# Turning batch 0's context with TensorE instead of transposing DMAs in a cross-attention kernel's lead-in

## The edit

For batch 0, TensorE transposes the raw float32 context (eight 128x128 transposes a chunk) into two banks: banks 0 and 1 for chunk 1, banks 2 and 3 for all others. ScalarE copies the turned chunk twice, as FP16 to its place as the high part, and as float32 to a scratch tile; GpSimd subtracts one from the other to form the low part. VectorE forms the low part of the first step's keys by a subtraction, in place of the matmul with the negative identity and ScalarE's second copy. The first context chunk is loaded ahead of the query and key weights, and all loads of the context go through SyncE's queue, batch 1's directly behind. Batch 1's context is still split in the loop and turned by DMAs there.

```diff
+BY_PE = 8
+TURNED = ((2, 3), (0, 1))
...
             sp.dma_start(x_sb[:, :, :], x.rearrange("b (t p) c -> p (b t) c", p=P)).then_inc(s_x, 16)
+            sp.dma_start(*first_context(0)).then_inc(s_ctx[0], 16)
             load_wqk(0, 0)
-            for u in range(BY_SP):
+            for u in range(1, KCH):
                 sp.dma_start(*first_context(u)).then_inc(s_ctx[u], 16)
+            load_wv(0, 0)
+            load_wqk(1, ORDER[1][0])
...
-            turn_context(0, 0)
-            for u in range(1, KCH + 1):
-                if u < KCH:
-                    turn_context(u, 0)
-                turn_context(u - 1, 1)
-                if u == 3:
-                    load_wv(0, 0)
-                    load_wqk(1, ORDER[1][0])
             for u in range(KCH):
                 load_context(u)
...
+            def turn_first(j):
+
+                pe.wait_ge(s_ctx[j], 16)
+                if j >= 2:
+                    pe.wait_ge(s_hc, 1 if j == 2 else j)
+                for c in range(NC):
+                    for t in range(CS):
+                        mm = pe.transpose(ps[:, TURNED[j == 1][c], t * P:(t + 1) * P],
+                                          first_context(j)[0][:, t, c * P:(c + 1) * P], ident[:, :])
+                mm.then_inc(s_tn, 1)
...
-            def subtract_high(j):
-
-                pe.wait_ge(s_kh, j + 1)
-                pe.matmul(ps[:, (PV, PK)[j % 2], :], minus[:, :], k_p[:, 0, 0, 512 * j:512 * (j + 1)],
-                          start=False, stop=True, skip_group_check=True).then_inc(s_kn, 1)
...
             pe.wait_ge(s_const, 3)
+            turn_first(0)
             transposes_x()
+            turn_first(1)
             project_first_k(0, 0)
             pe.wait_ge(s_xc, NC)
             project_q(0, 0, 0)
             project_first_k(0, 1)
-            pe.wait_ge(s_const, 5)
+            turn_first(2)
             for j in range(KCH):
                 if j + 1 < KCH:
                     for part in range(2):
                         project_first_k(j + 1, part)
-                subtract_high(j)
+                if j + 3 < BY_PE:
+                    turn_first(j + 3)
+                if j == 0:
+                    pe.wait_ge(s_hc, 2)
                 maxima(2 * j, 0, 0)
                 maxima(2 * j + 1, 0, 0)
...
-            def take_low_k(j):
-                act.wait_ge(s_kn, j + 1)
-                nc.scalar.activation(k_p[:, 0, 1, 512 * j:512 * (j + 1)], ps[:, (PV, PK)[j % 2], :], ACT.Copy) \
-                    .then_inc(s_kl, 1)
+            def turned_first(j):
+                act.wait_ge(s_tn, j + 1)
+                turned = ps[:, TURNED[j == 1][0]:TURNED[j == 1][0] + 2, :]
+                nc.scalar.activation(ctx_hi[:, 0, j, :, :], turned, ACT.Copy)
+                at_least(act, s_lc, j - 1)
+                nc.scalar.activation(copies[:, j % 2, :, :], turned, ACT.Copy).then_inc(s_hc, 1)
...
             split_k(0, 0)
-            for u in range(BY_SP, KCH):
-                act.dma_start(*first_context(u)).then_inc(s_ctx[u], 16)
-                if u == BY_SP + 1:
-                    split_context_high(act, 0)
-            split_context_high(act, 1)
+            turned_first(0)
             act.wait_ge(s_xt, NC)
             for c in range(NC):
                 nc.scalar.activation(xnT[:, c, :], ps[:, MX + c, :], ACT.Copy).then_inc(s_xc, 1)
-            split_context_high(act, 2)
+            turned_first(1)
             take_q(0)
-            split_context_high(act, 3)
             for j in range(KCH):
                 take_k(j, 0, 0, (PV, PK)[j % 2])
-                if j >= 1:
-                    take_low_k(j - 1)
-                if j + LEAD < KCH:
-                    split_context_high(act, j + LEAD)
+                if j + 2 < BY_PE:
+                    turned_first(j + 2)
...
             take_q(0)
+            take_k(0, 0, 0, PV)
             for j in range(KCH):
                 maxima(2 * j, 0)
...
+                if j + 1 < BY_PE:
+                    take_k(j + 1, 0, 0, (PV, PK)[(j + 1) % 2])
                 maxima(2 * j + 1, 0)
...
-            for i in range(KCH + EARLY):
-                split_context_low(pool, nc.gpsimd, i)
+            for i in LOWS:
+                if i >= BY_PE:
+                    split_context_low(pool, nc.gpsimd, i)
+                else:
+                    pool.wait_ge(s_hc, i + 1)
+                    nc.gpsimd.tensor_tensor(ctx_lo[:, 0, i, :, :], copies[:, i % 2, :, :], ctx_hi[:, 0, i, :, :],
+                                            ALU.subtract).then_inc(s_lc, 1)
```

More of the change, by code:

```diff
@@ L63 @@
 EARLY = 0
-BY_SP = 3
+BY_PE = 8
+TURNED = ((2, 3), (0, 1))
+LOWS = tuple(range(KCH))
 SPLIT_AT = {g: (KCH + EARLY + g // 2, g % 2) for g in range(2 * (KCH - EARLY))}
@@ L125, in perceiver @@
         level = sb("level", [P, P], FP16)
-        minus = sb("minus", [P, P], FP16)
         spare = sb("spare", [P, TK * 2])
@@ L170, in perceiver @@
             .rearrange("p (n h q) -> p n h q", n=NP, h=2)
+        copies = psums[:, :, :, :, :].rearrange("p b k h q -> p b k (h q)")
         nat = spare[:, :].bitcast(FP16).rearrange("p (n i w) -> p n i w", n=NAT, i=2)
@@ L250, in perceiver @@
         s_xc = sem("s_xc")
+        s_tn = sem("s_tn")
+        s_hc = sem("s_hc")
+        s_lc = sem("s_lc")
         s_th = sem("s_th")
@@ L254, in perceiver @@
         s_dl = [sem(f"s_dl{i}") for i in range(NAT)]
-        s_kn = sem("s_kn")
         s_t2 = sem("s_t2")
@@ L375, in split_context_high @@
                 act.wait_ge(s_raw[u], 32)
-            if i >= NAT:
+            if i >= NAT + BY_PE:
                 act.wait_ge(s_dh[i % NAT], 16)
@@ L388, in split_context_low @@
             if 1 in halves:
-                eng.wait_ge(s_th, i + 1)
+                eng.wait_ge(s_th, i - BY_PE + 1)
             else:
                 eng.wait_ge(s_t2, i - KCH - EARLY + 1)
-            if i >= NAT:
+            if i >= NAT + BY_PE:
                 eng.wait_ge(s_dl[i % NAT], 16)
@@ L1291, in low_done @@
                     if i < KCH + EARLY:
-                        sp.wait_ge(s_tl, i + 1)
+                        sp.wait_ge(s_tl, i - BY_PE + 1)
                     else:
@@ L1298, in turn_context @@
                 else:
-                    sp.wait_ge(s_th, i + 1)
+                    sp.wait_ge(s_th, i - BY_PE + 1)
                     if b == 1 and u >= 1:
@@ L1376, in project_k @@
                 if n == FIRST1:
-                    pe.wait_ge(s_dh[j], 32)
-                    pe.wait_ge(s_dl[j], 32)
+                    pe.wait_ge(s_dh[j], 32 if j >= BY_PE else 16)
+                    pe.wait_ge(s_dl[j], 32 if j >= BY_PE else 16)
                 keys = slice(512 * j, 512 * (j + 1))
@@ L1384, in project_k @@
                 mm.then_inc(s_k, 1)
+            def turn_first(j):
[7 more added lines that the diff above has]
+                mm.then_inc(s_tn, 1)
             def project_first_k(j, part):
-                keys, bank = slice(512 * j, 512 * (j + 1)), (PV, PK)[j % 2]
+                bank = (PV, PK)[j % 2]
                 if part == 0:
@@ L1392, in project_first_k @@
                         pe.wait_ge(s_wkl, 1)
-                    pe.wait_ge(s_dh[j], 16)
+                    if j < BY_PE:
+                        pe.wait_ge(s_hc, j + 1)
+                    else:
+                        pe.wait_ge(s_dh[j], 16)
                     for w in (wk_hi, wk_lo):
@@ L1398, in project_first_k @@
                     return
-                pe.wait_ge(s_dl[j], 16)
+                if j < BY_PE:
+                    pe.wait_ge(s_lc, j + 1)
+                else:
+                    pe.wait_ge(s_dl[j], 16)
                 for c in range(NC):
@@ L1814, in _ @@
                     split_k(1, 1)
-            take_low_k(KCH - 1)
             take_q(1)
@@ L2018, in last_step @@
                     beside(2 * pair + 1)
-            nc.vector.memset(ps[:, ACC, 0:4 * AW], 0.0)
             nc.vector.memset(m_neg[:, :, :], 0.0).then_inc(s_mz, 1)
@@ L2059, in _ @@
             pool.wait_ge(s_const, 4)
-            nc.gpsimd.tensor_scalar(minus[:, :], ident[:, :], -1.0, None, ALU.mult).then_inc(s_const, 1)
             tail_constants(pool)
-            for i in range(KCH + EARLY):
-                split_context_low(pool, nc.gpsimd, i)
+            for i in LOWS:
+                if i >= BY_PE:
+                    split_context_low(pool, nc.gpsimd, i)
+                else:
+                    pool.wait_ge(s_hc, i + 1)
+                    nc.gpsimd.tensor_tensor(ctx_lo[:, 0, i, :, :], copies[:, i % 2, :, :], ctx_hi[:, 0, i, :, :],
+                                            ALU.subtract).then_inc(s_lc, 1)
             def step(n):
```

## What the kernel has to compute

```python
def _L0_xattn_ref(query, key, value, w_q, w_k, w_v, w_o):      # query (2, 256, 256), key = value = ctx (2, 4096, 256)
    q = (query @ w_q).reshape(B, Q, 16, 64).transpose(0, 2, 1, 3)
    k = (key @ w_k).reshape(B, Kl, 16, 64).transpose(0, 2, 1, 3)
    v = (value @ w_v).reshape(B, Kl, 16, 64).transpose(0, 2, 1, 3)
    attn = jax.nn.softmax(jnp.einsum('bhqd,bhkd->bhqk', q, k) * 64 ** -0.5, axis=-1)
    out = jnp.einsum('bhqk,bhkd->bhqd', attn, v)
    return out.transpose(0, 2, 1, 3).reshape(B, Q, 1024) @ w_o

x = x + _L0_xattn_ref(_layernorm(x), ctx_1024, ctx_1024, ...)
x = x + _L0_attn_ref(_layernorm(x), ...)     # 16 heads of 16, hyperbolic distance
x = x + _L0_ffn_ref(_layernorm(x), ...)      # one of 8 experts for each token
```

## The kernel as it stood

| what | value |
|---|---|
| time, median of 3 runs | 1125.2 us (1120.56 to 1126.07) |
| profiled execution: its own time, its span | 1122.71 us, 1121.0 us |
| TensorE matmuls busy | 1039.6 us (93%) |
| VectorE, ScalarE, GpSimd busy | 807.4, 791.6, 676.6 us |
| TensorE in the chain that ended last | 81% |
| TensorE busy from 8 to 16, 16 to 24, 24 to 32, 32 to 40 us | 1.94, 4.11, 6.32, 5.59 us of 8 |
| TensorE busy from 64 to 72 us (within the steps) | 7.95 us of 8 |

### Its profile

How to read it: one execution, slowest core, us unless ns; L and a number is a source line. 1 busy time by engine, 2 the same in 40 slices (tenths; PEclk the granted TensorE clock), 3 DMA queues, 4 the chain that set the end, 5 groups by cost and what they waited for, 6 DMA issues and landing times.

```text
span 1121.0 us, 36561 instructions
## 1 busy us (share of the span) xinstructions
PE 1039.6 (93%) x15373; PEld 775.5 (69%) x15373; DVE 807.4 (72%) x1056; ACT 791.6 (71%) x1452; POOL 676.6 (60%) x613
## 2 busy tenths in 40 slices
PE   3799999999999999999999999999999999766788
PEld 1376777777777777777777777777767777543466
DVE  2788887777777777777777777767777759457442
ACT  3587777777777777777777777777867756798754
POOL 5266666666666666666666666776654546735133
PEclk9999999999999999999999999999999999787699
DMA  8931320000000000000000000003000100000000
GB/s 238 257 74 35 63 55 7 16 7 17 7 17 6 17 8 16 7 17 7 16 7 17 8 16 7 17 7 120 6 3 7 51 28 3 2 1 1 1 1 20
DMA packets 59381, 33.83 MB, mean 30 GB/s; under 512 B 35643, under 2 KB 56147, under 8 KB 59219
## 3 DMA queue, kind: packets, MB, share of 16 engines
q1 hardware_dynamic: 58498, 28.87, 10.2%
q10 hardware_dynamic: 720, 2.62, 0.7%
HBM read 22.57 MB, written 0.52 MB: 21 GB/s over the span
## 4 chain that ended last, share of the span: by engine, by line
PE 81%; DVE 7%; issue 4%; ACT 3%; POOL 2%; DMA 2%; SPq 0%; ACTq 0%; POOLq 0%; DVEq 0%
PE ps L1420 15%; PE ps L1382 14%; PE ps L1502 13%; PE ps L1449 6%; PE ps L1548 5%; PE ps L1543 5%; PE ps L1546 5%; PE ps L1490 4%; PE ps L803 2%; PE ps L763 2%; POOL psums L2082 2%; PE ps L1481 1%; PE ps L1367 1%; PE ps L579 1%; DMA ctx_hi<-spare 1%
## 5 line engine op out<-in xcount | busy, mean ns | idle before, releaser
L2082 POOL TENSOR_TENSOR psums<-probs 128x512 f16<-128x512 f32 x512 | 590.1, 1174 | 328.2 <-ACT probs L1727 274.9
L1718 ACT ACTIVATE probs<-ps 128x512 f32<-128x512 f32 x512 | 279.7, 600 | 193.2 <-PE ps L1502 192.1
L1896 DVE TENSOR_REDUCE m_part<-ps 128x2 f32<-128x1024 f32 x256 | 312.7, 1224 | 139.5 <-PE ps L1449 138.1
L1727 ACT ACTIVATE probs<-probs 128x512 f16<-128x512 f32 x384 | 242.0, 632 | 0.3
L1502 PE MATMUL ps<-q_hi,k_p 64*128 64x256 f16 x2048 | 211.1, 269 | 0.0
L1543 PE MATMUL ps<-v_sb,probs 128*128 128x65 f16 x2048 | 205.3, 192 | 4.5 <-POOL psums L2082 4.4
L1546 PE MATMUL ps<-v_sb,probs 128*128 128x64 f16 x2048 | 205.2, 192 | 0.0
L1548 PE MATMUL ps<-v_sb,psums 128*128 128x65 f16 x2048 | 204.8, 194 | 0.0
L1543 PEld LDWEIGHTS ps<-v_sb,probs 128*128 128x128 f16 x2048 | 188.4, 98 | 19.6 <-POOL psums L2082 6.1
L1546 PEld LDWEIGHTS ps<-v_sb,probs 128*128 128x128 f16 x2048 | 188.0, 97 | 16.0
L1548 PEld LDWEIGHTS ps<-v_sb,psums 128*128 128x128 f16 x2048 | 188.1, 97 | 0.0
(11 more groups left out here) (246 smaller groups left out, 1670.7 us busy)
## 6 DMA issues: line engine op xcount, KB each, us to landing
ctx_hi<-in_L_ffn_W_dram SPq DMA_DIRECT2D x2, 2048.0 KB, 10.1
wqk_raw<-in_L_xattn_w_q_dram SPq DMA_DIRECT2D x16, 128.0 KB, 2.3
wqk_raw<-in_L_xattn_w_k_dram SPq DMA_DIRECT2D x16, 128.0 KB, 2.6
k_p<-in_ctx_dram ACTq DMA_DIRECT2D x4, 512.0 KB, 8.3
wv_raw<-in_L_xattn_w_v_dram SPq DMA_DIRECT2D x16, 128.0 KB, 2.4
wo_raw<-in_L_xattn_w_o_dram SPq DMA_DIRECT2D x16, 128.0 KB, 2.1
ctx_hi<-in_ctx_dram SPq DMA_DIRECT2D x7, 256.0 KB, 5.7
ctx_lo<-in_ctx_dram SPq DMA_DIRECT2D x7, 256.0 KB, 6.4
```

Source lines behind the costliest of these rows:

```text
L1718: nc.scalar.activation(p_raw[:, s:s + 2, h, :], ps[:, score_bank(n, pair, h), :].rearrange("p (k q) -> p k q", k=2), ACT.Exp, scale=XSCALE ...
L1727: nc.scalar.activation(p_hi[:, s % NP, :, :], p_raw[:, s % NX, :, :], ACT.Copy) \
L1896: nc.vector.tensor_reduce(m_part[:, j, t, :], ps[:, bank:bank + 2, :], AX.X, ALU.max) \
L2082: nc.gpsimd.tensor_tensor(p_lo[:, s % NP, :, :].rearrange("p h q -> p (h q)"), p_raw[:, s % NX, :, :].rearrange("p h q -> p (h q)"), p_hi[ ...
```

## Timing with the edit

About level: a run takes 0.4% less time than it did.

The changed kernel takes 1118.68 us (median of 22 runs, 1114.70 to 1122.04) against 1122.36 us before (22 runs, 1119.88 to 1126.40): ratio 0.996, 95% interval 0.9951 to 0.997. It is faster, by about 3.7 us. The ratios of this text are recorded estimates of their own with their intervals, not quotients of the two medians (1118.68 by 1122.36 is 0.9967).

What follows compares the result with a forecast made beforehand. Only the lead-in (52.80 of 1121.0 us) was to change: first maximum about 24 us, then a 25.5 to 27 us loop, tail unchanged; net 1 us saved or nothing, up to 3. Expected 1123.5 us, range 1118.5 to 1127.5.

Steps and rivals of the forecast that it cites:

- the first maximum at 24 us: Lead-in: the first maximum's reduction was put at about 24 us, against 26.91 before, not the full 8 us earlier.
- a loop of 25.5 to 27 us behind it: Lead-in, first to last maximum: 25.5 to 27 us, against 23.6 before, so ending at 49.5 to 51 us.
- an unchanged tail: Lead-in, behind the last maximum up to the main loop's start: claimed to stay as before.
- the change acts on the lead-in alone: Lead-in, ending at 52.80 us of 1121.0: the loop behind keeps its instructions, so the sum is its start's shift.
- the early row: TensorE's early turning in the lead-in: eight transposes, one context chunk, taken as 1.94 us.
- The late key weights: Start of the lead-in: key weights land about a microsecond later, and VectorE's split of them stands before the normalisation.
- The forecast's 25.3 us: VectorE in the lead-in's loop: eight chunks at 3.13 us (2.44 before) with two weight splits, about 25.3 us.
- The forecast's way to a slower kernel: Lead-in: turning stays at 1.94 + 2.2 us a chunk, last maximum near 54 us, time 1129 us.

## Looking back

### Why the prediction had the place right and its sum wrong

The main cause: turning batch 0's context on TensorE removes the wait for transposing DMAs ahead of the first keys, so that the first maximum's reduction starts at 21.93 us instead of 26.91. With turning on TensorE and the low key parts formed as before the kernel took 1117.56 us, ratio 0.994; with the low key parts moved to VectorE and the DMAs kept it took 1124.65, ratio 1.0017. The load order is no cause either: with the key weights loaded first again the changed kernel took 1118.0 us, 0.995 of before. One part is not separated: in each of the kernels that gained, all context loads stood on SyncE's queue, where before five of the eight went through ScalarE's, and no run undid that by itself. The trace of before speaks against it as the cause, since the first chunk had come through SyncE's queue there too and was ready to be turned at 9.49 us; the next 10.26 us were the transposing DMA's. But the loads on ScalarE's queue were among those in flight then, so a share of theirs in its delay is not ruled out.

The forecast added up three terms, and all three failed: the first maximum at 24 us, a loop of 25.5 to 27 us behind it, and an unchanged tail.

- Right: the change acts on the lead-in alone, and the gain stays within half a per cent. Span minus loop start is 1068.2 us in both profiles. The direction held. But 3.7 us were gained, where the sum gave 1 us or nothing and the stated 1123.5 us was 1.7 under 1125.2. That 1118.68 us lies just above the range's lower end of 1118.5 is in part luck: the range was set against 1125.2, the median of three runs, and over 22 runs the kernel before took 1122.36.
- Mis-sized: the first maximum, put at about 24 us. The forecast gave no sum for it; it priced four chunks turned ahead of it by the early row, 1.94 us each. It came at 21.93. The first chunk was turned while TensorE would have waited for the layer norm; busy from 10.77 us on, TensorE then reached its full pace, so that the third and fourth chunk took 1.04 and 1.06 us and the query projection 1.13, where it took 1.91 before. The late key weights were foreseen and came true (their split began at 7.55 us instead of 6.66). How much they cost depends on a chance meeting: with the low key parts formed as before, and with the idle time filled, the normalisation met GpSimd's subtraction and the first reduction came at 24.31 and 23.91 us.
- Mis-sized: the loop from the first to the last reduction. Forecast 25.5 to 27 us, measured 24.02 (21.93 to 45.95), against 23.6 before. VectorE's operations were added up by their recorded durations, 1.22 and 0.69 us. (The forecast's 25.3 us is not even that sum: eight times 3.13 is 25.0, and with two weight splits of 0.42 us 25.9.) Back to back they start 1.13 and 0.60 us apart (three reductions end after 3.47 us), and one of the eight low key parts is done before the loop: 16 x 1.13 + 7 x 0.60 + 2 x 0.33 for the weight splits = 22.9 us; the rest of the 24.02 is waiting. Turning and ScalarE's copies were to alternate at about 3.5 us a chunk, with TensorE waiting each time. It waited for the copies twice, 0.82 and 0.18 us, and then a chunk took 3.18 us of TensorE's own work.
- Wrong: "the tail behind it stays". From the last reduction's end to the loop start the kernel needed 2.30 us before and 3.73 after. TensorE is idle for most of 40 to 44 us, waiting for VectorE's reductions; then its granted clock falls to half, and the projections that end the lead-in take 2.00 and 1.58 us instead of 1.06 and 1.31. With TensorE's idle time filled by 14 unused matmuls the clock stayed at 1.00 and this stretch took 2.30 us again, 1.43 less. That VectorE's added work brings this about is not shown: with the low key parts formed as before the clock fell as well and the stretch took 3.98 us. Which part of the change tips it stays open.
- The forecast's way to a slower kernel, turning at the early pace throughout, did not come: only the first two chunks took 1.94 and 1.91 us, all others 1.04 to 1.07.

Net, two terms were too dear and one too cheap. The end of the last reduction came 3.5 to 5 us ahead of the forecast, and 1.43 us of that were lost again behind it.

The Trainium skill's page "VectorE: DVE Perf Modes" (section "The three transpose paths") gives a 128x128 transpose of bf16 data as 390 ns on TensorE and 1309 ns by DMA, and in its section "Rules for kernel authors" advises TensorE where the result may lie in PSUM. No run here times a single bf16 transpose. The advice held in this case: a chunk of eight float32 transposes took 1.06 us at full pace, while one transposing DMA held its queue 1.3 us and landed after 3.3 us in the median, the first after 10.3.

### What to carry to other kernels

Here a transposing DMA that was issued while the context was still loading landed after 10.3 us instead of 3.3, and TensorE stood idle for 7.98 us behind it; turning on TensorE moved the whole chain forward. Add up an engine's loop by the distance of starts in a run of the same operations, not by their recorded durations. And when a stage's limit moves from TensorE to another engine, look at the granted clock of the stage behind it: TensorE's short idle times can be paid for there.

### What the runs showed of the hardware

- TensorE's granted clock fell to 0.5 behind a stretch in which it was busy 1.18 of 4 us, no single wait being longer than 1.34 us; behind a stretch of 3.85 of 4 us it did not. Four float32 matmuls of 256 columns then took 2.07 and 1.13 us.
- With the key weights loaded first, TensorE ran nothing but transposes from 9.29 to 13.35 us, and three groups of eight took 1.94, 1.59 and 1.04 us: it reached its full pace on transposes alone.
- A VectorE tensor_scalar of 128x256 float32 took 2.21 us instead of 0.40 in the kernel that turns on TensorE and forms the low key parts as before. It started at 10.95 us, just behind a GpSimd subtraction of 128x1024 that ran from 10.84 to 13.01, and ended at 13.16. The Trainium skill's page "SBUF — State Buffer" (section "SBUF: two separate sides") says that GpSimd and a VectorE operation in a two-port mode share one pair of ports as an exclusive lock, held for a whole instruction. The trace agrees in that one operation waited until the other had ended, and the other three kept their 0.40 us; in which mode it ran is not recorded.
- How often that meeting occurs in the changed kernel was not settled. Two of the three profiles with the context ahead of the key weights have it, and each of these two was the slowest execution of its kernel, of four and of seven.
